# A graph network's relational layers: products of all rows with all relation matrices in DRAM, gathered by the edges

### What does this kernel compute?

```python
# layers 0, 1, 2: W_r = sum_b coef[r, b] * bases[b]
hs = h[src]
c = coef[etype]
m = c[:, 0:1] * (hs @ bases[0])
for b in range(1, bases.shape[0]):
    m = m + c[:, b:b + 1] * (hs @ bases[b])
agg = jax.ops.segment_sum(m, dst, num_segments=h.shape[0])
return agg + h @ loopw + bias            # then relu, + h; after layer 2 a layernorm
# layers 4, 5
xt = jnp.einsum('nd,rde->rne', x, W)
msg = xt[rel, src]
agg = jax.ops.segment_sum(msg, dst, num_segments=x.shape[0])
return jax.nn.relu(agg + x @ SW + b)     # after layer 5: + x, a layernorm
# layers 3 and 6: the mean of x[src] by destination, concatenated with x, @ W.T + b, layernorm
```

### Which lines change?

A relational layer now starts from a DRAM table of 53,248 rows: each of the 6,656 (padded) rows multiplied by each of the eight matrices. TensorE makes it 128 rows at a time in two products of 128x512 (`multiply`), ScalarE evacuates them (`keep_xw`) and SyncE stores 512 KB (`store_xw`). For layers 1, 2 and 5 the products of a chunk are made one chunk behind its finishing in the layer before; for layers 0 and 4 all are made ahead of the edges. The edges gather row `8 * src + type` of this table, so the one-hot has 16 keys and one product a tile gives what VectorE adds; there are no sums by relation, no evacuation of them and no mixing. The ring has 32 slots, and a round is 32 tiles where it was 16. Finished chunks of layers 0, 1 and 4 stay in SBUF (`hT`), without transposes and stores of rows. The clearing of the mean layers' tables is issued between the stores of layer 0. The bodies of the mean layers are as they were.

```diff
+DEEP = 4 * HALF
+ROUNDS = TILES // DEEP
+HALVES = TILES // HALF
...
-        tables = [nc.dram_tensor(f"h_table{n}", (NP, D), F32, kind="Internal").ap() for n in range(2)]
+        rows_table = nc.dram_tensor("rows_table", (NP, D), F32, kind="Internal").ap()
+
+        xw_tables = [nc.dram_tensor(f"xw_table{n}", (NP * N_RELS, D), F32, kind="Internal").ap() for n in range(2)]
...
+        def store_xw(eng, r, c):
+
+            for s in range(SUB):
+                n = r * SUBS + SUB * c + s
+                eng.wait_ge(xw_ready, 2 * n + 2)
+                first = (SUB * c + s) * D * N_RELS
+                eng.dma_start(xw_tables[r % 2][first:first + D * N_RELS, :].rearrange("(p e) d -> p (e d)", e=N_RELS),
+                              xw[:, s, :]).then_inc(xw_out[s], 16)
...
+                for s in range(SUB):
+                    pool.wait_ge(xw_out[s], 16 * CHUNKS * (r + 1) + 16)
...
-                    for i in range(TURNS):
-                        for h in range(2):
-                            pool.wait_ge(summed[2 * h + 1], k + (i + 1))
-                            apart(pool)
-                            for s in range(HALF * h, HALF * (h + 1)):
-                                nc.gpsimd.indirect_dma_start(
-                                    out=rows_in[:, s, :], out_offset=None, in_=rows_of[:, :],
-                                    in_offset=bass.IndirectOffsetOnAxis(ap=srcT_i[:, i * RING + s:i * RING + s + 1], axis=0),
-                                ).then_inc(gathered[s], 16)
+                    for g in range(HALVES):
+                        pool.wait_ge(summed, base * 8 + (2 * g + 2))
+                        apart(pool)
+                        for t in range(HALF * g, HALF * (g + 1)):
+                            nc.gpsimd.indirect_dma_start(
+                                out=gather_in[:, t % DEEP, :], out_offset=None, in_=xw_tables[r % 2],
+                                in_offset=bass.IndirectOffsetOnAxis(ap=srcT_i[:, t:t + 1], axis=0),
+                            ).then_inc(gathered[t % DEEP // 4], 16)
...
+            def keep_xw(r, c):
+
+                for s in range(SUB):
+                    n = r * SUBS + SUB * c + s
+                    act.wait_ge(xw_out[s], 16 * (r * CHUNKS + c) + 16)
+                    for e in range(2):
+                        act.wait_ge(xw_done, 2 * n + e + 1)
+                        act.activation(xw[:, s, e * 512:(e + 1) * 512], SUM[e][:, :], ACT.Copy).then_inc(xw_ready, 1)
...
-                    def evacuate(i, k):
...
+            def multiply(r, c):
+
+                layer = [x for x in LAYERS if x["kind"] == REL][r]
+                W = mix_w if layer["lin"] < 3 else rel_w[:, layer["lin"] - 3, :, :]
+                for s in range(SUB):
+                    n = r * SUBS + SUB * c + s
+                    at = (SUB * c + s) * D
+                    for e in range(2):
+                        if n:
+                            pe.wait_ge(xw_ready, 2 * n + e - 1)
+                        nc.tensor.matmul(SUM[e][:, :], nodes[layer["src"]][:, at:at + D],
+                                         W[:, 4 * e:4 * e + 4, :].rearrange("p e d -> p (e d)"),
+                                         start=True, stop=True).then_inc(xw_done, 1)
...
-                    def messages(i, k):
...
+                    def messages(i, R):
+                        for q in range(8):
+                            g = q // 4
+                            if q % 4 == 0:
+                                pe.wait_ge(onehot_ready, R * 2 + (g + 1))
+                                pe.wait_ge(added, R * DEEP + (RING * g + RING))
+                            pe.wait_ge(gathered[q], i * 64 + (GATHER_PASS * r + 64))
+                            for t in range(4 * (q % 4), 4 * (q % 4) + 4):
+                                last = nc.tensor.matmul(MSG[g][:, t * WIN:(t + 1) * WIN], gather_in[:, RING * g + t, :],
+                                                        near_hot[:, g, t, :], start=True, stop=True)
+                            last.then_inc(summed, 1)
...
+                def rel_step(c, j, end):
+                    if not layer["norm"]:
+                        if is_chunk(c - 1):
+                            if c == 1 and layer["lin"] + 1 < 3:
+                                pe.wait_ge(part, layer["lin"] + 2)
+                            pe.wait_ge(y_ready, c + r * CHUNKS)
+                            multiply(r + 1, c - 1)
+                        return
...
+            compose(0)
...
+                if rel and layer["lin"] + 1 < 3:
+                    dve.wait_ge(xw_done, 2 * SUBS * (r + 1))
+                    compose(layer["lin"] + 1)
```

More of the change, by code:

```diff
@@ L76 @@
 ]
+STORES = [x["norm"] and (n + 1 == len(LAYERS) or LAYERS[n + 1]["kind"] == MEAN) for n, x in enumerate(LAYERS)]
 REL_BEFORE = [sum(x["kind"] == REL for x in LAYERS[:n]) for n in range(len(LAYERS) + 1)]
@@ L79 @@
 NORM_BEFORE = [sum(x["norm"] for x in LAYERS[:n]) for n in range(len(LAYERS) + 1)]
-KEPT_BEFORE = [sum(not x["norm"] for x in LAYERS[:n]) for n in range(len(LAYERS) + 1)]
 def chunk_loop(eng, step):
@@ L111, in edge_passes @@
                 opened(p)
-            with eng.Fori(0, TURNS) as i:
-                turn(i, eng.snap(P * (before * TURNS) + p * TURNS + i))
+            with eng.Fori(0, ROUNDS) as i:
+                turn(i, eng.snap(P * (before * ROUNDS) + p * ROUNDS + i))
             if moved:
@@ L118, in edge_chunks @@
 def edge_chunks(nc, eng, P, more, before, turn, round_end, step, last):
-    def rounds(c):
-        start = eng.value_load(round_end[0:1, bass.ds(c, 1)], min_val=0, max_val=TURNS)
-        end = eng.value_load(round_end[0:1, bass.ds(c + 1, 1)], min_val=0, max_val=TURNS)
+    start = eng.value_load(round_end[0:1, 0:1], min_val=0, max_val=ROUNDS)
+    for c in range(CHUNKS):
+        end = eng.value_load(round_end[0:1, c + 1:c + 2], min_val=0, max_val=ROUNDS)
         with eng.If(start < end):
             with eng.Fori(0, end - start) as n:
[L126 to L136, removed]
+                i = nc.s_assert_within(start + n, min_val=0, max_val=ROUNDS - 1,
+                                       skip_runtime_bounds_check_because="rounds before end, which is ROUNDS at most")
+                turn(i, eng.snap(P * (before * ROUNDS) + more * ROUNDS + i))
+        step(c, c % 2, end)
+        start = end
     for c in range(CHUNKS, last):
-        step(c, c % 2, c // 2, None)
+        step(c, c % 2, None)
 def is_chunk(c):
@@ L218, in build @@
         coef = sb("coef", [128, 3, N_RELS, N_BASES])
-        rows_in = sb("rows_in", [D, RING, D])
+        ring = sb("ring", [D, RING * D + RING * COLS])
+        rows_in = ring[:, 0:RING * D].rearrange("p (s d) -> p s d", d=D)
+        gather_in = ring[:, 0:DEEP * D].rearrange("p (s d) -> p s d", d=D)
         onehot = sb("onehot", [D, RING, KEYS])
-        sums = sb("sums", [D, 2, N_RELS, HALF, WIN])
+        work = sb("work", [D, 2 * N_RELS * RING * WIN])
+        xw = work[:, :].rearrange("p (s k) -> p s k", s=SUB)
+        near_hot = onehot[:, 0:4, :].rearrange("p a b -> p (a b)").rearrange("p (g t v) -> p g t v", g=2, v=WIN)
         dst_f, type_f = (onehot[0:BLOCK, HALF * h:HALF * (h + 1), :].rearrange("p s k -> p (s k)")
@@ L233, in build @@
         win_rows = rows_in[0:WIN, :, :]
-        spread = sums[0:WIN, :, :, :, :].rearrange("p h r t v -> p (h r t v)")
-        scat = sb("scat", [D, RING, COLS])
+        spread = work[0:WIN, 0:N_RELS * RING * WIN]
+        scat = ring[:, RING * D:].rearrange("p (s c) -> p s c", c=COLS)
         shares_in = [hT[:, n * RING * COLS:(n + 1) * RING * COLS].rearrange("p (a k c) -> p a k c", a=SHARES, c=COLS)
@@ L271, in build @@
         passes_set = sem("passes_set")
[L272 to L276, removed]
+        gathered = [sem(f"gathered{q}") for q in range(DEEP // 4)]
+        idx_ready = sem("idx_ready")
+        onehot_ready = sem("onehot_ready")
+        summed = sem("summed")
         added = sem("added")
+        xw_done = sem("xw_done")
+        xw_ready = sem("xw_ready")
+        xw_out = [sem(f"xw_out{s}") for s in range(SUB)]
         pass_moved = sem("pass_moved")
@@ L319, in dma_before @@
         def dma_before(l, j):
-            return sum(len(range(j, CHUNKS, buffers)) for buffers in (2 if x["kind"] == REL else 4 for x in LAYERS[:l])
-                       if j < buffers)
+            stored = [2 if x["kind"] == REL else 4 for n, x in enumerate(LAYERS[:l]) if STORES[n]]
+            return sum(len(range(j, CHUNKS, buffers)) for buffers in stored if j < buffers)
         def shares_before(m, j):
@@ L372, in _, with clear @@
                 load_sources(h, HALF * h)
-            sp.wait_ge(zeros_set, 1)
             cleared = [shares[m][a].rearrange("(p r) c -> p r c", p=D) for m in range(2) for a in range(SHARES)]
[L376 to L385, removed]
+            zero_rows = zeros[:, :].rearrange("p (r c) -> p r c", c=COLS)
+            def clear(first, count):
```

(121 more changed lines are left out.)

134 lines of the change are left out of this document (55 added, 79 removed).

### What does the profiler show before the change?

One profiled execution on the slowest core, in us unless ns is written; L12 is line 12 of the kernel. 1 busy time (PEld: TensorE's weight loads), 2 busy tenths in 40 slices (PEclk: granted clock), 3 DMA queues, 4 the chain that ended last, 5 costly groups with the idle time before them and its releaser, 6 DMA issues. The chain is left out here.

```text
span 8630.9 us, 115552 instructions
## 1 busy us (share of the span) xinstructions
PE 5931.2 (69%) x27756; PEld 5108.2 (59%) x27757; DVE 2778.0 (32%) x13253; ACT 1301.8 (15%) x3064; POOL 6633.8 (77%) x5897
## 2 busy tenths in 40 slices
PE   6666666666667677667676667666666676767675
PEld 5565555665566666666665456555555666666564
DVE  3222232223223343333333322222232343333333
ACT  1111111111111111111111211111111111111112
POOL 6777777777777768888888677777777768888886
PEclk7777777777777765555555777777777765555556
DMA  3222322222222225555555422222222245555556
GB/s 108 82 81 82 84 54 55 56 55 57 53 55 55 56 62 76 76 74 75 75 74 71 111 53 56 54 56 53 52 56 54 56 72 76 74 76 74 76 74 118
DMA packets 578867, 594.93 MB, mean 69 GB/s; under 512 B 128465, under 2 KB 470718, under 8 KB 578494
## 3 DMA queue, kind: packets, MB, share of 16 engines
q0 software_dynamic: 373312, 383.17, 27.6%
q1 hardware_dynamic: 170246, 190.65, 7.7%
q10 hardware_dynamic: 35192, 19.90, 0.8%
HBM read 431.39 MB, written 161.82 MB: 69 GB/s over the span
## 5 line engine op out<-in xcount | busy, mean ns | idle before, releaser
L509 POOL DMA_INDIRECT rows_in<-h_table,edges_i x3328 | 3167.9, 952 | 1078.3 <-issue 1060.9
L478 POOL DMA_INDIRECT share<-scat,place x1664 | 2598.9, 1562 | 573.8 <-issue 282.7
L774 PE MATMUL sum<-onehot,rows_in 128*128 128x128 f32 x8320 | 1788.2, 344 | 1153.7 <-DMA rows_in<-h_table,edges_i 908.9
L774 PEld LDWEIGHTS sum<-onehot,rows_in 128*128 128x128 f32 x8320 | 1400.0, 236 | 1512.8 <-DMA rows_in<-h_table,edges_i 1080.0
L806 PE MATMUL msg<-rows_in,sums 16*128 16x128 f32 x3328 | 1268.2, 482 | 901.1 <-ACT sums L601 899.3
L979 DVE TENSOR_TENSOR acc<-msg,acc 128x16 f32 x4160 | 728.7, 175 | 3454.4 <-PE msg L781 2970.5
L806 PEld LDWEIGHTS msg<-rows_in,sums 16*128 16x128 f32 x3328 | 881.2, 322 | 988.0 <-issue 501.6
L781 PE MATMUL msg<-sums,mix_w 128*128 128x128 f32 x4992 | 1106.3, 411 | 273.2 <-ACT sums L587 272.4
L587 ACT ACTIVATE sums<-sum 128x512 f32<-128x512 f32 x1040 | 620.9, 597 | 4271.1 <-PE sum L774 4203.1
L781 PEld LDWEIGHTS msg<-sums,mix_w 128*128 128x128 f32 x4992 | 1024.4, 313 | 346.9 <-issue 345.8
L509 POOL DMA_INDIRECT rows_in<-in_x_dram,edges_i x832 | 787.8, 947 | 274.6 <-issue 262.8
(11 more groups left out here) (141 smaller groups left out, 2191.1 us busy)
## 6 DMA issues: line engine op xcount, KB each, us to landing
edges_i<-in_src_dram SPq DMA_DIRECT2D x210, 512.0 KB, 3.9
rows_in<-h_table,edges_i POOLq DMA_INDIRECT x3328, 2.5
share<-zeros SPq DMA_DIRECT2D x104, 258.0 KB
rows_in<-h_table SPq DMA_DIRECT2D x1664, 8.0 KB
share<-scat,place POOLq DMA_INDIRECT x1664, 3.4
hT<-share SPq DMA_DIRECT2D x80, 258.0 KB, 4.7
h_table<-rows ACTq DMA_DIRECT2D x65, 256.0 KB, 2.4
rows_in<-in_x_dram,edges_i POOLq DMA_INDIRECT x832, 2.5
```

What stands on the lines that cost most here:

```text
L478: nc.gpsimd.indirect_dma_start(out=shares[m][a], out_offset=bass.IndirectOffsetOnAxis(ap=place[:, q // 2, 4 * (q % 2) + a:4 * (q % 2) + a ...
L509: nc.gpsimd.indirect_dma_start(out=rows_in[:, s, :], out_offset=None, in_=rows_of[:, :], in_offset=bass.IndirectOffsetOnAxis(ap=srcT_i[:, ...
L774: last = nc.tensor.matmul(SUM[q % 2][:, t * KEYS:(t + 1) * KEYS], rows_in[:, 4 * q + t, :], onehot[:, 4 * q + t, :], start=True, stop=True)
```

### How long did it take before?

| | |
|---|---|
| median of 3 runs | 8628.0 us (8622.93 to 8628.46) |
| the profiled execution's own time | 8632.62 us |
| its span in the profile | 8630.9 us |
| busy: PE, PEld | 69%, 59% |
| busy: DVE, ACT, POOL | 32%, 15%, 77% |
| mean granted TensorE clock | 0.673 of full speed |

### What did the forecast say?

The prediction took GpSimd's queue of gathers to bound the relational layers; 130 + 115 + 60 + 16 - 30 = +291 us gave 8,919 us. It forecast 8,910 us, range 8,800 to 9,080, slower at 0.93.

### What happened to the run time?

New time over old: 1.0334, so slower.

The changed kernel takes 8917.56 us (median of 8 runs, 8913.88 to 8922.06) against 8629.07 us for the one before in the same comparison: a ratio of 1.0334, 95% interval 1.0323 to 1.0345, or 288.5 us more. The profiled execution has a span of 8914.7 us, 283.8 us over that of before.

What follows compares the result with a forecast made beforehand.

Steps and rivals of the forecast that it cites:

- That the queue sets the pace: Relational layers: GpSimd issues one gather every 1.25 us, 832 a layer unchanged; TensorE held it up only 7.9 us together.
- The strongest way to a faster kernel: Gap after each gather: a ring of 32 halves its 0.31 us, saving 640 us, to 8,280 us; chance of faster 0.05.
- The freed engines at 30 us in all: Relational layers: work taken off TensorE, ScalarE and VectorE, and the doubled ring, save some 30 us in all.
- 104 products at 1.15 us, about 115 us a table: Table building before a layer's first gather: 104 products of 128x512, about 115 us; paid in full in layers 0 and 4.
- the 15 us for composing the matrices: Ahead of layer 0's products: composing the matrices first adds some 15 us, making layer 0 cost 130 us.
- The writes take at least 95 us and hide behind the products: Table stores: 27.3 MB at queue q1's 287 GB/s take at least 95 us, hidden behind the products.
- The tails: Ahead of layers 1, 2 and 5: 24 products, 26 us; a gap of some 37 us replaces 17.12, 60 us for three.
- rounds of 32 tiles end later than the chunks of 512 destinations do: Tails ahead of layers 1, 2 and 5: why the last three chunks' products, 24 or 26 us, cannot hide in the gathers.
- The two layers ending in a norm at 8 us each: The two layers ending in a norm: some 8 us of tail each, 16 us in the sum.
- the sum of 8,919 us: Whole kernel: the predicted additions less the 30 us saved, +291 us in all; the forecast itself was given as 8,910 us.
- the fear that the products would run at half the clock throughout (9,100 us): Table products on TensorE: at half the clock, the time comes nearer 9,100 us; no separate chance given.

### Why was the prediction right?

The main cause of the 288.5 us is that GpSimd's queue of gathers sets the length of a relational layer, before and after, and that the change put the building of a table in front of it: 121.9 us more ahead of layer 0, 102.6 ahead of layer 4, 58.7 ahead of layers 1, 2 and 5 together. Leaving out the tables of layers 2, 4 and 5 took 140.4 us away again.

**That the queue sets the pace, so that work taken off the other engines wins next to nothing: right.** One gather every 1.25 us, 800 in 1,000 us, was measured before and after. The strongest way to a faster kernel, as the prediction had it, was that a ring twice as deep would halve the gap of 0.31 us after each gather; the gap after the change is 0.30 us. With seven of eight mixing products left out of the kernel before, the time fell by 18.1 us. With half of layer 5's gathers left out of the kernel after, it fell by 526.5 us. A gather kept its length when its rows came from a table of 27.3 MB in place of one of 3.4 MB (6,656 rows of 512 bytes): 952 ns before, 950 after. The Trainium skill says in "Perfetto Trace Analysis", under "DMA Instruction — SWDGE (GPSIMD)", that the profile's record of such a transfer ends when its descriptors are written, not when the data has moved; the trace agrees, with records of 0.95 us and 2.5 us from issue to landing. By that reading the 0.95 us are GpSimd's own time; no run here changed the size of a gathered row to test it.

**The freed engines at 30 us in all: the right side, but too much.** TensorE held the queue up for 29.2 us before and 6.4 after, 22.8 less. The stretches of gathers became only 10.7 us shorter, and all that is not a pause 7.9 us: apart from the pauses, the queue's idle time that is put down to nothing the profile shows ("issue") grew by 17.1 us. Why it did stays open.

**104 products at 1.15 us, about 115 us a table: the mechanism right, the size too high.** (104 times 1.15 is 119, which the sum took as 115.) They took 0.96 us each, 100 us for 104, from 5,016.8 to 5,116.5 us ahead of layer 4, then 4.5 us until the first gather. This is the group of layer 4's products after the change, with the records' lowest, median and highest ns and their first and last start:

```profile
L737 PE MATMUL sum<-rel_w,xT x208: 592/592/1193, 5016.8 to 5115.9; 128*128 128x512 f32 x104
```

The price had come from 13 products by the loop matrix, 14.90 us, in a short stretch with a granted clock of 0.89 and with longer evacuations (0.69 us against 0.60, as they add a bias). In the changed kernel 13 such products, ahead of layer 1, run at a clock of 1.00 and take 13.5 us, 1.04 each; the rest, 0.08 us, fits the longer evacuation, which was not tested. So layer 4 cost 102.6 us more where 115 was said. In layer 0 the 15 us for composing the matrices came out: the products start 16.2 us after the time at which the gathers had started. With the products behind that, layer 0 cost 121.9 us where 130 was said.

**The writes take at least 95 us and hide behind the products: hidden, yes; at least 95 us, no.** In the changed kernel ScalarE waited for a store once, for 2.9 us, in 520 evacuations. With one product for each 128 rows in place of two, the same 27.3 MB went at 364 GB/s, in 75 us of building. The 287 GB/s were an average over a queue whose packets hold 1.1 KB in the mean (190.65 MB in 170,246), and no bound for these stores.

**The tails, the pauses ahead of layers 1, 2 and 5 in which the last products are made, at 60 us more: 58.7 us, by a cause that was partly wrong.** In each, 24 products stood after the last gather, 25 to 27 us of TensorE where 26 was said. The reason given, that rounds of 32 tiles end later than the chunks of 512 destinations do, fits chunks 11 and 12 in layer 0, finished after the last gather, but not chunk 10, which was finished 75 us before its eight products began: the lag of one chunk held them back. Nor did the 24 all count: with those eight made among the gathers the time was the same (8916.73 us), because TensorE then waits 7 us for VectorE to add the last tiles. What counts is that wait and the 16 products of the last two chunks. That the sum came out is in part luck here.

**The two layers ending in a norm at 8 us each: 5.3 and 3.2 us.** Small and on the right side.

The measured time is 1.4 us short of the sum of 8,919 us, with terms that missed by up to 22 us each and partly cancel: that closeness is luck. That the queue sets the pace and the tables stand in front of it is not: it was shown by taking either away.

### What carries over to other kernels?

Look first for the queue that runs without a break, and ask of a change whether it alters the number of its entries; engines that wait for it have time to give, and emptying them is worth at most what they held it up: here they had held it up for 29.2 us, and its stretches became 10.7 us shorter. A table that must be whole before the first lookup is paid in full wherever nothing runs beside it, however cheap it makes the lookups. Before moving work out of a tail, see what its engine would wait for instead.

### What did the runs show of the hardware?

TensorE's granted clock fell when work was taken off it, with no effect on the gathers' pace: 0.73 of full speed in 1,000 us of gathers before, 0.55 after, 0.50, the lower of its two levels, with one mixing product of eight, and 800 gathers in each. While layer 0's table is built, where TensorE is busy throughout, the clock is 1.00, the upper one. The Trainium skill says in "TensorE: Matmul & The Clock Gate", under "What's actually happening", that the engine is throttled by default and activity releases it; the trace agrees, as layer 0's first products, after 12 us of idle, leave records of up to 1,219 ns and the later ones 592. So the fear that the products would run at half the clock throughout (9,100 us) did not come true.

Writing 27.3 MB beside the gathers did not lengthen them: layer 4's took 1,047.5 us with it and 1,047.7 without, layer 1's 1,047.0 and 1,046.4.
